# Router logits with the weights stationary, in four groups of PSUM rows, folded by two products

### What is the reference?

```python
xn3 = _layernorm(x)                         # rows of 512
probs = jax.nn.softmax(xn3 @ Wr + br, -1)   # Wr is 512 x 8
gates, ids = jax.lax.top_k(probs, 2)
```

### What was edited?

The router's weights lie in tiles padded with zeros from 8 to 32 columns. `logits` makes four products, block kk of the weights stationary (128 x 32) and the block's 256 rows moving; each writes its own group of 32 PSUM rows, so the four partial sums are not added. VectorE copies the 128 x 256 result over block 0 of `xn3T`. `fold_logits`, called in the second tile of the values behind that tile's first block, makes two products with this copy stationary and a 0/1 matrix `fold` (128 x 8) moving, which adds the four groups and turns the result; the bias is added as before. GpSimd fills the padding and builds `fold` while the phase is set up. In `ending` the same is done in `psQ` with the copy in `elg`.

```diff
+        sel, fold = sb("sel", [P, G]), sb("fold", [P, NE])
+        elg = PT[:, 0, 0, 0, :]
# GpSimd, end of ones_rows
+                g.memset(wr[:, :, NE:], 0.0).then_inc(setup, 1)
+                g.memset(fold[:], 0.0).then_inc(setup, 1)
+                for kk in range(KD):
+                    pool.wait_ge(setup, MADE + 4 + kk)
+                    g.affine_select(out=fold[:], in_=fold[:], compare_op=ALU.not_equal, fill=1.0, base=-DK * kk,
+                                    pattern=[[-1, NE]], channel_multiplier=1).then_inc(setup, 1)
# TensorE, v_tile
                     for kk in range(KD):
+                        if prev2 and t and kk == 1:
+                            fold_logits()
                         mm = split_mm(v_bank(b, t)[:], cx_h[:, kk, c], cx_l[:, kk, c], w_h[2][:, kk, :], w_l[2][:, kk, :],
                                       kk == 0, kk == KD - 1)
# TensorE, logits
+                    for kk in range(KD):
+                        mm = pe.matmul(psV[kk * DK:(kk + 1) * DK, 0:S], wr[:, kk, :], xn3T[:, kk, :], start=True, stop=True)
+                    mm.then_inc(r_mm, 1)
+                def fold_logits():
+                    pe.wait_ge(lg_s, 2 * (b - 2) + 1)
                     for t in range(TT):
-                        for kk in range(KD):
-                            mm = pe.matmul(psV[:, t * NE:(t + 1) * NE], xn3T[:, kk, t * P:(t + 1) * P], wr[:, kk, :],
-                                           start=kk == 0, stop=kk == KD - 1)
+                        mm = pe.matmul(psV[:, S + t * NE:S + (t + 1) * NE], xn3T[:, 0, t * P:(t + 1) * P], fold[:], start=True, stop=True)
                     mm.then_inc(r_mm, 1)
# TensorE, ending
                 logits(Y)
+                fold_logits(Y)
                 turn_rows(X, xnl)
                 logits(X)
+                fold_logits(X)
# VectorE, body
                 if more:
                     moments(b, ln, st, mv, ve)
+                if prev2:
+                    dve.wait_ge(r_mm, 2 * (b - 2) + 1)
+                    dve.tensor_copy(xn3T[:, 0, :], psV[:, 0:S]).then_inc(lg_s, 1)
# VectorE, ending
                 moments(X, ln3, st3, mv3, ve3)
-                router(Y)
+                lay_logits(Y)
                 dve.wait_ge(cx_lo, KD * B)
                 normalize(X, ln3, xa, mv3, rs3, rstd3, xnl)
+                router(Y)
+                lay_logits(X)
                 router(X)
```

More of the change, by code:

```diff
@@ L71, in __init__ @@
         self.bqc, self.bkc, self.bvc = sb("bqc", [P, KD]), sb("bkc", [P, KD]), sb("bvc", [P, KD])
-        self.wr, self.brb = sb("wr", [P, KD, NE]), sb("brb", [P, NE])
+        self.wr, self.brb = sb("wr", [P, KD, 32]), sb("brb", [P, NE])
         self.w_ld, self.w_hi, self.w_lo = [sem(f"w_ld{i}") for i in range(2)], sem("w_hi"), sem("w_lo")
@@ L1013, in attention_phase @@
         ident, half, ones = sb("ident", [P, P]), sb("half", [P, TT]), sb("ones", [P, DK])
-        sel = sb("sel", [P, G])
+        sel, fold = sb("sel", [P, G]), sb("fold", [P, NE])
         xa, xres, xn = sb("xa", [P, TT, D]), sh.xres, sb("xn", [P, TT, D])
@@ L1055, in attention_phase @@
         MADE = 10
+        FOLD = MADE + 4 + KD
         ione, grows = sb("ione", [P, NE], I32), sh.raw[:, 4 * EARLY * NE:(4 * NE + 5) * EARLY]
@@ L1464, in pv @@
                     if j == 2 and prev2:
-                        pe.wait_ge(lg_s, b - 1)
+                        pe.wait_ge(lg_s, 2 * (b - 1))
                     for half_, w in enumerate((V[v], None)):
@@ L1508, in logits @@
                         pe.wait_ge(x2_s, 2 * (b - 1))
+                    if isinstance(b, int) and b == 2:
+                        pe.wait_ge(setup, FOLD)
+                    for kk in range(KD):
[3 more added lines that the diff above has]
+                    pe.wait_ge(lg_s, 2 * (b - 2) + 1)
                     for t in range(TT):
-                        for kk in range(KD):
-                            mm = pe.matmul(psV[:, t * NE:(t + 1) * NE], xn3T[:, kk, t * P:(t + 1) * P], wr[:, kk, :],
-                                           start=kk == 0, stop=kk == KD - 1)
+                        mm = pe.matmul(psV[:, S + t * NE:S + (t + 1) * NE], xn3T[:, 0, t * P:(t + 1) * P], fold[:], start=True, stop=True)
                     mm.then_inc(r_mm, 1)
@@ L1683, in logits, with fold_logits @@
                     if hb == X:
-                        pe.wait_ge(lg_s, X)
+                        pe.wait_ge(lg_s, 2 * X)
                     else:
                         pe.wait_ge(mr_s, KD * B)
+                    for kk in range(KD):
+                        mm = pe.matmul(psQ[kk * DK:(kk + 1) * DK, 0:S], wr[:, kk, :], xn3T[:, kk, :], start=True, stop=True)
+                    mm.then_inc(r_mm, 1)
+                def fold_logits(hb):
+                    pe.wait_ge(lg_s, 2 * hb + 1)
                     for t in range(TT):
-                        for kk in range(KD):
-                            mm = pe.matmul(psQ[:, t * NE:(t + 1) * NE], xn3T[:, kk, t * P:(t + 1) * P], wr[:, kk, :],
-                                           start=kk == 0, stop=kk == KD - 1)
+                        mm = pe.matmul(psQ[:, S + t * NE:S + (t + 1) * NE], elg[:, t * P:(t + 1) * P], fold[:], start=True, stop=True)
                     mm.then_inc(r_mm, 1)
@@ L2028, in body @@
                     dve.wait_ge(setup, MADE + 2)
-                    dve.wait_ge(lg_s, X - 2)
+                    dve.wait_ge(lg_s, 2 * (X - 2))
                     early.shifted()
@@ L2041, in body @@
                 if prev2:
-                    dve.wait_ge(r_mm, b - 1)
+                    dve.wait_ge(r_mm, 2 * (b - 1))
                     for t in range(TT):
                         ins = dve.tensor_tensor(lg[:, bass.ds((b * TT + (t - 2 * TT)) * NE, NE)],
-                                                psV[:, t * NE:(t + 1) * NE], brb[:], ALU.add)
+                                                psV[:, S + t * NE:S + (t + 1) * NE], brb[:], ALU.add)
                     ins.then_inc(lg_s, 1)
@@ L2088, in row_stats, with lay_logits @@
                     stats(hb, ln3, xa if hb == X else xres, st3, t)
+                def lay_logits(hb):
+                    dve.wait_ge(r_mm, 2 * hb + 1)
+                    dve.tensor_copy(elg, psQ[:, 0:S]).then_inc(lg_s, 1)
                 def router(hb):
-                    dve.wait_ge(r_mm, hb + 1)
+                    dve.wait_ge(r_mm, 2 * hb + 2)
                     for t in range(TT):
                         ins = dve.tensor_tensor(lg[:, (hb * TT + t) * NE:(hb * TT + t + 1) * NE],
-                                                psQ[:, t * NE:(t + 1) * NE], brb[:], ALU.add)
+                                                psQ[:, S + t * NE:S + (t + 1) * NE], brb[:], ALU.add)
                     ins.then_inc(lg_s, 1)
@@ L2918, in block_kernel @@
             small = [(col[:], src.rearrange("(k p) -> p k", p=P)) for col, src in ((sh.bqc, bq), (sh.bkc, bk), (sh.bvc, bv))]
-            small.append((sh.wr[:], Wr.rearrange("(k p) n -> p k n", p=P)))
+            small.append((sh.wr[:, :, 0:NE], Wr.rearrange("(k p) n -> p k n", p=P)))
             small.append((sh.brb[:], br.rearrange("(o n) -> o n", o=1).broadcast_to([P, NE])))
```

### What does the profiler show before the change?

The page is one execution under the profiler, slowest core; times in us unless marked ns, Lnnn a source line. Parts: engine busy times, 40 slices in busy tenths (PEclk is TensorE's granted clock), DMA queues, the critical chain, the costliest instruction groups (busy, mean ns, idle before and its releaser), DMA issues. The chain is left out here.

```text
span 2508.8 us, 48016 instructions
## 1 busy us (share of the span) xinstructions
PE 2397.1 (96%) x16966; PEld 2121.4 (85%) x16966; DVE 1495.2 (60%) x2609; ACT 1213.9 (48%) x1952; POOL 654.9 (26%) x1047
## 2 busy tenths in 40 slices
PE   6999999999998799999999993899999999999998
PEld 5999999999997688888888872688898888888887
DVE  6887887887886466666667676534333333334332
ACT  6665665665663445444444444244444443434442
POOL 3111111111113454545454521203031120303031
PEclk9999999999999899999999995999999999999999
DMA  4111111111114767676767642315242343414230
GB/s 135 42 37 44 51 35 45 50 35 45 50 38 141 195 169 205 163 192 175 187 180 189 177 114 97 113 68 136 77 113 80 101 119 95 113 68 119 80 90 21
DMA packets 237796, 262.29 MB, mean 105 GB/s; under 512 B 71258, under 2 KB 161370, under 8 KB 237521
## 3 DMA queue, kind: packets, MB, share of 16 engines
q1 hardware_dynamic: 196400, 237.48, 33.0%
q0 software_dynamic: 41120, 21.67, 4.6%
HBM read 183.73 MB, written 68.80 MB: 101 GB/s over the span
## 5 line engine op out<-in xcount | busy, mean ns | idle before, releaser
L2785 DVE TENSOR_TENSOR d_h_l<-d_hf,d_h_h 128x616 fp32r<-128x616 f32 x124 | 99.2, 800 | 389.7 <-ACT d_h_h L2592 389.7
L2490 PE MATMUL d_psH<-d_xgT_h,d_w_l 128*128 128x308 f32 x1024 | 314.7, 307 | 3.7 <-ACT d_hf L2647 2.3
L2647 ACT ACTIVATE d_hf<-d_psH,d_b1c 128x308 f32<-128x308 f32 x256 | 130.8, 518 | 386.0 <-PE d_psH L2492 385.1
L2491 PE MATMUL d_psH<-d_xgT_l,d_w_h 128*128 128x308 f32 x1024 | 311.5, 304 | 0.0
L2492 PE MATMUL d_psH<-d_xgT_h,d_w_h 128*128 128x308 f32 x1024 | 311.3, 304 | 0.0
L439 PE MATMUL a_psP<-s_xnT_h,s_w_l 128*128 128x256 f32 x1024 | 297.1, 290 | 7.5 <-ACT a_zs L691 2.7
L440 PE MATMUL a_psP<-s_xnT_l,s_w_h 128*128 128x256 f32 x1024 | 290.5, 284 | 0.0
L441 PE MATMUL a_psP<-s_xnT_h,s_w_h 128*128 128x256 f32 x1024 | 289.9, 283 | 0.0
L2443 POOL DMA_INDIRECT out_dram<-d_ob,d_to x35 | 91.7, 2620 | 597.0 <-ACT d_ob L2664 588.4
L2490 PE MATMUL d_psO<-d_w_h,d_h_l 128*123 128x512 f32 x620 | 244.2, 394 | 0.0
L2492 PE MATMUL d_psO<-d_w_h,d_h_h 128*123 128x512 f32 x620 | 244.0, 394 | 0.0
(11 more groups left out here) (479 smaller groups left out, 6145.5 us busy)
## 6 DMA issues: line engine op xcount, KB each, us to landing
d_w<-in_W_dram SPq DMA_DIRECT2D x64, 1024.0 KB, 6.1
b_qst<-qs_d SPq DMA_DIRECT2D x48, 512.0 KB, 6.9
b_kst<-ks_d SPq DMA_DIRECT2D x96, 256.0 KB, 4.2
s_raw<-in_x_dram SPq DMA_DIRECT2D x16, 512.0 KB, 3.5
s_xres<-in_x_dram SPq DMA_DIRECT2D x16, 512.0 KB, 3.6
x_d<-s_xres SPq DMA_DIRECT2D x16, 512.0 KB, 2.8
s_raw<-in_ctxT_dram SPq DMA_DIRECT2D x16, 512.0 KB, 6.6
b_xa<-x_d SPq DMA_DIRECT2D x16, 512.0 KB, 7.7
```

The source lines that it names most:

```text
L2490: pe.matmul(out, lo_w, hi_x, start=first, stop=False)
L2491: pe.matmul(out, hi_w, lo_x, start=False, stop=False)
L2647: act.activation(hf[:, m % 2, n * HALF:(n + 1) * HALF], psH[n][:, 0:HALF], ACT.Silu, bias=b1c[par][:, m:m + 1]).then_inc(silu_s, 1)
L2785: dve.tensor_tensor(out, a, b_, ALU.subtract).then_inc(done, 1)
```

### How fast was the old version?

| what | value |
|---|---|
| time, median of 3 runs | 2509.89 us |
| profiled execution, its own time | 2510.38 us |
| its span in the profile | 2508.8 us |
| TensorE matmuls busy | 2397.1 us, 96% of the span |
| VectorE busy | 1495.2 us, 60% |
| ScalarE busy | 1213.9 us, 48% |
| GpSimd busy | 654.9 us, 26% |
| mean granted TensorE clock | 0.977 |

### Did it help?

The kernel needs nearly the same time, 0.24% more.

| kernel | time, median | against the kernel before on the same chip, 95% interval |
|---|---|---|
| before | 2511.31 us (20 runs) | |
| changed | 2516.89 us (20 runs) | 1.0024 (1.0017 to 1.0031) |

What follows compares the result with a forecast made beforehand. TensorE was taken to set the pace in the batch loop. From 2509.9 us, plus 4.6 for the batches, plus 0.8 for setup, minus 1.7 at the end, came 2513.6; predicted 2513 us, between 2505 and 2521.

Steps and rivals of the forecast that it cites:

- The saved time is lost in the wait: Batch loop, values' second tile: waits for ScalarE's copy, starts at most 0.1 us earlier; fold adds 0.43: plus 0.33 us a batch.
- The cost of the new products: TensorE, each batch: logits 0.44 us instead of 1.70, fold 0.43 us; its work falls by about 0.83 us.
- The end of the phase: Last group's logits, alone on the path at the lower clock: shorter logits and earlier normalization give back 1.7 us.
- The setup on GpSimd: Building the fold matrix on GpSimd, busy just then: may cost 0.5 to 1 us once.
- The rival with the granted clock: Each batch's new stall lowers the clock, 2 us at half speed: 14 times 1 us, 2528 us; any slower result 0.19.

### Why was the prediction nearly right, and what it missed?

The forecast was 2513 us within 2505 to 2521 us, little change; measured were 2516.9 us, 0.24% above the kernel before. That the number came so near is in part luck: the sum lacked a cost of 4.4 us in the loop, and part of that was cancelled at the end of the phase, by 1.6 us that hang on where the granted clock fell.

**Main cause.** The change takes 4 of 16 matmul records (and as many weight loads) a batch from TensorE, and nothing of that comes back, because the next tile must wait for a copy on ScalarE; the fold, placed behind that wait, is paid in full, and the shorter program moves an instruction fetch into a critical transfer. The first costs 0.33 us in each batch (4.3 us in 13 periods, each from the start of the values' first tile in one batch to that in the next), the second 4.4 us in seven of them. With the fold ahead of the wait and the number of TensorE instructions restored, the ratio went from 1.0024 to 0.9979, and the 13 periods from 567.9 to 558.1 us (559.3 us before the change).

**The saved time is lost in the wait: right, in size too.** The step was that the values' second tile cannot start before ScalarE has copied the first one out, which stands behind an exponential, and that the fold adds its time behind this: plus 0.33 us a batch. The six batches of 13 that no fetch of instructions disturbed are longer by 0.33 us in the mean. Moving the fold ahead of the tile took 0.4 to 0.6 us off such batches, and putting the copy ahead of the exponential took 0.42% off the changed kernel and nothing off the kernel before.

**The cost of the new products: right in sum, wrong in parts.** The logits were put at 0.44 us and hold TensorE's queue for 0.57 us; the fold was put at 0.43 us and holds it for 0.36 us. The first error hardly matters, since a stall follows; with the second, some comes on top as a longer pitch of the next product (0.32 us, where 0.23 us is usual), 0.45 us in all.

**The DMA: the term that was missing.** The sum counted engines alone and took transfers to be as before. But the shorter program shifted the 16 KB fetches of instructions against the batches. In each batch three transfers load q for the next one, and stores of K tiles are queued behind them. Where a fetch came 5 to 6 us behind the issue of this load, ScalarE, which waits for such a store, started 11.0 to 11.2 us after it instead of 10.3 to 10.5, TensorE waited for ScalarE, and the batch took another 0.6 to 0.8 us. Restoring the number of instructions, with more work for TensorE, brought all fetches out of this stretch and removed the long batches (13 periods of 564.7 instead of 567.9 us). One DMA engine ends late there: in the last 0.4 us before the store lands the transfers take 6.6 to 8.6% of the 16 engines' time, about one engine's, in all six such batches, and 56 to 86% in those without a fetch. The fetches are TensorE's: one comes every 256 of its instructions in the mean, and a batch went from 769 of them, three fetches almost exactly, to 761, so that the fetches came later from batch to batch. The Trainium skill, "Runtime: NRT & Kernel Launch", section "Instruction fetch mechanics", says that an engine's sequencer refills its instructions in blocks of 16 KiB over a DMA queue of its own, and that crossing a block is mostly hidden. The block agrees with the trace (1.77 MB in 108 packets is 16.4 KB each). That a crossing is mostly hidden fits most fetches here, but not those in the load of q, which cost 0.6 to 0.8 us a batch.

**The end of the phase: gain in the right place, under-sized.** 1.7 us were expected back, from shorter logits and an earlier normalization, and 3.1 us came. By the rows, 0.9 us is the last logits, shorter at the same granted clock of 0.50 (2.69 against 3.62 us), and 0.6 us the earlier normalization, which starts 1.58 instead of 2.15 us behind the first logits of the end. The other 1.6 us stands ahead of these logits: from the last products of the output projection to them it was 5.25 us before and 3.64 us after. In the profiled execution before, the granted clock was at 0.50, the lower of its two levels (1.2 GHz), from 1506.63 to 1510.04 us, under these products and most of the eight transposes behind them (1.87 us); after, it was still at 1.00, the higher level (2.4 GHz), and the transposes took 1.03 us. That this 1.6 us is the change's doing is not shown: in four of the five experiments' traces the clock dips at another place near the end of the phase, first at 1476 to 1484 us. What decides when it falls there was not tried.

**The setup on GpSimd: nearly free.** 0.5 to 1 us was allowed for. GpSimd took about 1.5 us more (its first conversion behind the setup began at 822.16 instead of 819.86 us, of which 0.8 us was there before the added work). The first of the batches counted in the periods started 0.9 us later, so at most about 0.1 us came from it.

**The rival with the granted clock did not come.** A stall in each batch could have lowered it and made 2528 us; but in the changed kernel's trace the granted clock is 1.00, the higher level, from 839 to 1521 us, through all the batches. The wait of 2.25 us that the rival was drawn from does not carry it either: the changed kernel has the same wait (2.24 us), and its clock stayed at 1.00 for 6 us behind it, where it had fallen after 0.6 us before the change.

### What carries over to other kernels?

Before cutting work from the busiest engine, look at what the next long instruction behind that work waits for: if a copy on another engine ends at the same moment, the work was filling a wait, and only a change of that engine's order frees the time (here the reordering was worth nothing before the cut and 0.42% after it). Put added work ahead of such a wait, not behind it. When a batch's length jumps between two values, compare the DMA view of a long and of a short one, the instruction queue included: the length of a program written out in full is itself a parameter of its transfers' timing. Here it was 8 instructions of 769 in a batch that mattered, since a fetch came every 256.

### What did the hardware show beyond that?

A fetch of 16 KB of instructions, an estimated 0.8% of the time of 16 engines in 11.5 us, was enough to delay a store by 0.7 us, when it fell into the middle of the burst of transfers that the store waits in; at the burst's start it cost about 0.3 us (ScalarE freed after 10.67 us in the changed kernel, after 10.6 to 10.8 us with the fold moved ahead), and at its end, where it stands in every batch of the kernel before, nothing that shows. And four f32 products of 32 columns against 256, in four groups of PSUM rows, held TensorE for 0.57 us, where the same logits with the activations stationary held it for 1.70 us.
